# Graph network and mixture of experts: neighbour sums of a node group in two column parts, with 14 count tiles ahead of them

**Profiler page.** The page is one execution under the profiler, slowest core; times in us unless marked ns, Lnnn a source line. Parts: engine busy times, 40 slices in busy tenths (PEclk is TensorE's granted clock), DMA queues, the critical chain, the costliest instruction groups (busy, mean ns, idle before and its releaser), DMA issues.

```text
span 599.1 us, 13929 instructions
## 1 busy us (share of the span) xinstructions
PE 526.3 (88%) x4754; PEld 395.1 (66%) x4755; DVE 453.7 (76%) x982; ACT 281.3 (47%) x539; POOL 283.8 (47%) x240
## 2 busy tenths in 40 slices
PE   5898889899999998999999999861589999999970
PEld 3787879557566665666666665561578887888860
DVE  4888788884689999898989324289798767777772
ACT  3782877432352353336323400354277556565661
POOL 7461332230083256324443533531467777777753
PEclk9999899999999999999999999995799999999995
DMA  8436300300041433233322131792798888888865
GB/s 253 145 92 179 97 1 2 82 1 2 20 122 61 149 122 90 91 119 124 89 87 87 53 103 52 215 380 70 223 300 153 167 152 153 156 155 161 144 102 70
DMA packets 40061, 72.25 MB, mean 121 GB/s; under 512 B 12526, under 2 KB 16756, under 8 KB 39338
## 3 DMA queue, kind: packets, MB, share of 16 engines
q0 software_dynamic: 11840, 26.06, 23.8%
q1 hardware_dynamic: 21327, 31.08, 16.5%
q10 hardware_dynamic: 6834, 14.34, 7.5%
HBM read 43.97 MB, written 29.06 MB: 122 GB/s over the span
## 4 chain that ended last, share of the span: by engine, by line
PE 60%; DVE 21%; DMA 7%; issue 4%; ACT 4%; ACTq 1%; POOL 1%; SPq 0%; POOLq 0%; DVEq 0%; PEldq 0%
PE psum L1559 20%; PE psum L1713 10%; PE psum L1703 10%; PE psum L1598 6%; DVE hot_lo L1152 5%; PE psum L1543 5%; PE psum L1474 4%; DVE hot_key L1152 3%; PE psum L1680 3%; DMA bound_rows<-in_dst,chunk_i 2%; DVE stat L960 1%; DMA x_in<-in_x 1%; DMA dst_i<-in_dst 1%; DMA slot_rows<-edge_pairs,start_i 1%; DMA xt_d<-xt 1%
## 5 line engine op out<-in xcount | busy, mean ns | idle before, releaser
L733 ACT ACTIVATE counts<-psum 128x400 bf16<-128x400 f32 x125 | 61.5, 507 | 124.6 <-PE psum L1543 124.4
L1559 PE MATMUL psum<-counts,z_hi 125*128 125x500 bf16 x400 | 102.0, 376 | 2.8 <-ACT h L760 1.9
L1559 PE MATMUL psum<-counts,z_lo 125*128 125x500 bf16 x400 | 101.5, 376 | 0.0
L1152 DVE TENSOR_TENSOR hot_lo<-iota_lo,lo_w 128x1024 f16<-128x1024 f16 x125 | 99.7, 798 | 0.0
L1152 DVE TENSOR_TENSOR hot_key<-iota_key,key_w 128x800 f16<-128x800 f16 x125 | 80.0, 640 | 25.4 <-PE psum L1543 24.6
L672 POOL DMA_INDIRECT out_x<-y,target_i x47 | 75.1, 1598 | 36.4 <-issue 16.4
L1543 PEld LDWEIGHTS psum<-hot_key,hot_lo 128*128 128x128 f16 x1000 | 55.5, 97 | 25.8 <-issue 3.4
L634 POOL TENSOR_TENSOR xt<-xt_whole,xt 125x512 f16<-125x512 f32 x20 | 47.8, 2392 | 48.2 <-DVE xt L1192 35.4
L1559 PEld LDWEIGHTS psum<-counts,z_lo 125*128 125x128 f16 x400 | 39.3, 98 | 45.8 <-issue 1.1
L919 ACT ACTIVATE he<-psum,eb_col,up_undo 128x128 f32<-128x128 f32 x94 | 42.5, 457 | 55.5 <-PE psum L1703 53.4
L642 POOL TENSOR_TENSOR x_res<-x_res,b_row 125x512 f32<-125x512 f32 x19 | 29.7, 1571 | 81.7 <-DMA x_res<-in_x 81.7
(11 more groups left out here) (274 smaller groups left out, 1112.5 us busy)
## 6 DMA issues: line engine op xcount, KB each, us to landing
out_x<-x SPq DMA_DIRECT2D x20, 224.0 KB
xt_d<-xt SPq DMA_DIRECT2D x20, 224.0 KB
x_res<-in_x SPq DMA_DIRECT2D x19, 224.0 KB
up_raw<-in_L_ffn_W ACTq DMA_DIRECT2D x8, 512.0 KB, 4.0
up_d<-up_split ACTq DMA_DIRECT2D x8, 512.0 KB
w_both<-up_d SPq DMA_DIRECT2D x8, 512.0 KB, 8.0
w_raw<-in_L_ffn_W SPq DMA_DIRECT2D x8, 512.0 KB, 9.2
W_raw<-in_L_gnn_W ACTq DMA_DIRECT2D x2, 1024.0 KB, 5.4
```

Of the source, the lines that this page charges most:

```text
L733: act.activation(counts[:, it % 2, :, place:place + W], psum[:, WIN + w % 2, 0:MW].rearrange("p (w h) -> p h w", w=W), ACT.Copy).then_inc( ...
L1152: ins = dve.tensor_tensor(hot[:, w % RING].rearrange("p s (n two) -> p s n two", two=2), iota[:].rearrange("p (o n two) -> p o n two", o=1 ...
L1559: ins = mm(psum[:, AGG + c, 0:GN], half[:, t, c * 128:(c + 1) * 128], counts[0:P, g % 2, t], start=(t == 0 and n == 0), stop=(t == T - 1 a ...
```

**Starting point.**

- time, median of 3: 605.49 us (601.72, 605.49, 606.5)
- profiled execution: 600.85 us, its span 599.1 us
- mean granted clock of TensorE: 0.962
- busy: TensorE: 526.3 us, 88%
- busy: VectorE: 453.7 us, 76%
- busy: ScalarE: 281.3 us, 47%
- first sums matmul starts: 110.7 us
- last sums matmul starts: 381.6 us

**Computes.**

```python
def gnn(x, src, dst, W1, b1, W2, b2):
    agg = segment_sum(x[src], dst, num_segments=2500)
    h = relu((x + agg) @ W1 + b1)
    return h @ W2 + b2

def ffn(x, Wg, W1, b1, W2, b2):
    gate = softmax(x @ Wg)
    topv, topi = top_k(gate, 2)
    scores = ...                      # topv normalised, placed at topi
    for e in range(8):
        h = gelu(x @ W1[e] + b1[e])
        out = out + (h @ W2[e] + b2[e]) * scores[:, e:e+1]
    return out

x = x + gnn(layernorm(x), ...)
x = x + ffn(layernorm(x), ...)
```

**Change tried.** Two constants are new: `AHEAD_OF_SUMS = 14` and `PARTS`, the windows 0 to 11 and 12 to 24 of a group. The first layer makes 14 windows. Of the other 111 one is made per slot of the rounds, so rounds one to four make 25 each and the fifth makes 11. The sums of a group run as 20 tiles over columns 0 to 239 and then 20 tiles over columns 240 to 499, about 1.6 of these tiles per slot, and each part waits for its own windows alone. SyncE raises `counts_final` once per part. The `flag > 0` branches are not taken with these inputs.

```diff
--- before.py
+++ after.py
@@ -40,6 +40,8 @@
 G = 5
 GN = N // G
 WG = NW // G
+AHEAD_OF_SUMS = 14
+PARTS = (slice(0, 12), slice(12, WG))
 RING = 4
 NE, H, HC = 8, 256, 2
 DE = D + NE
@@ -375,7 +377,14 @@
             return n if n <= NE else None
 
         def counted(t):
-            return WG * max(t - FLAG_AT, 0) // (T - 1 - FLAG_AT)
+            return AHEAD_OF_SUMS * max(t - FLAG_AT, 0) // (T - 1 - FLAG_AT)
+
+        def among_sums(it, j):
+            w = AHEAD_OF_SUMS + WG * (it - 1) + j
+            return range(w, min(w + 1, NW))
+
+        def part_columns(part):
+            return slice(W * PARTS[part].start, W * PARTS[part].stop)
 
         def load_rows(eng, b):
             a, end = BATCHES[b]
@@ -447,8 +456,16 @@
                 for cut in CUTS:
                     sp.dma_start(x_res[cut, q], x[(4 * g + q) * P:(4 * g + q + 1) * P, :][cut]).then_inc(res_in[q], 16)
 
-            def group_counts(n, g):
-                return counts[:, g % 2], counts_d[n, :, :, g * GN:(g + 1) * GN]
+            def group_counts(n, g, columns=slice(0, GN)):
+                return counts[:, g % 2, :, columns], counts_d[n, :, :, g * GN + columns.start:g * GN + columns.stop]
+
+            def close_counts(g, part):
+                sp.wait_ge(S["counts_ready"], WG * g + PARTS[part].stop)
+                with sp.If(flag > 0):
+
+                    sp.dma_start(*group_counts(0, g, part_columns(part))).then_inc(S["counts_in"], 16)
+                    sp.wait_ge(S["counts_in"], 16 * (2 * g + part + 1))
+                sp.sem_inc(S["counts_final"], 1)
 
             def load_expert(e):
                 sp.dma_start(w1_both[e][:], up_d[e]).then_inc(ew_in[e], 16)
@@ -469,7 +486,9 @@
                     sp.wait_ge(S["w_split"], 1)
                     for q in range(4):
                         load_residual(0, q)
-                for g, q in ((it - 3, 3), (it - 2, 0), (it - 2, 1), (it - 2, 2)):
+                for n, (g, q) in enumerate(((it - 3, 3), (it - 2, 0), (it - 2, 1), (it - 2, 2))):
+                    if n == 1 and 0 <= it - 1:
+                        close_counts(it - 1, 1)
                     if 0 <= g:
                         store(g, q)
                         load_residual(g + 1, q)
@@ -479,12 +498,7 @@
                         sp.wait_ge(S["agg_main"], it)
                         sp.dma_start(*group_counts(1, it - 1)).then_inc(S["rest_in"], 16)
                 if it < G:
-                    sp.wait_ge(S["counts_ready"], WG * (it + 1))
-                    with sp.If(flag > 0):
-
-                        sp.dma_start(*group_counts(0, it)).then_inc(S["counts_in"], 16)
-                        sp.wait_ge(S["counts_in"], 16 * (it + 1))
-                    sp.sem_inc(S["counts_final"], 1)
+                    close_counts(it, 0)
 
             sp.dma_start(x_last[:], x[(T - 1) * P:T * P, :]).then_inc(S["eb_in"], 16)
             sp.wait_ge(S["up_out"], 32 * NE)
@@ -833,8 +847,8 @@
                     for m in range(KC):
                         relu_high(g, m)
                 for j in range(WG):
-                    if it < G:
-                        take_counts(WG * it + j)
+                    for w in among_sums(it, j):
+                        take_counts(w)
                     if it == 1 and 8 <= j < 8 + KC:
                         if j == 8:
                             act.wait_ge(S["late_in"], 64)
@@ -1229,8 +1243,8 @@
             for it in range(1, G + 1):
                 g = it - 2
                 for j in range(WG):
-                    if it < G:
-                        one_hots(WG * it + j)
+                    for w in among_sums(it, j):
+                        one_hots(w)
                     if it == 1 and j == 22:
                         gate_constants()
                     for at, back, q in ((4, 1, 3), (9, 0, 0), (14, 0, 1), (19, 0, 2)):
@@ -1544,21 +1558,22 @@
                        start=(k == 0), stop=(k == SL - 1))
                 ins.then_inc(S["win_done"], 1)
 
-            def sums_tile(g, t):
+            def sums_tile(g, part, t):
+                columns = part_columns(part)
                 if t == 0:
-                    pe.wait_ge(S["counts_final"], g + 1)
-                    if g == 0:
+                    pe.wait_ge(S["counts_final"], 2 * g + part + 1)
+                    if g == 0 and part == 0:
                         pe.wait_ge(S["z_ready"], T)
                         pe.wait_ge(S["rows_used"], SL)
-                if g == 0:
+                if g == 0 and part == 0:
                     pe.wait_ge(S["z_lo_ready"], t + 1)
                 for n, half in enumerate((z_hi, z_lo)):
                     for c in range(KC):
-                        if t == 0 and n == 0 and g >= 1:
+                        if t == 0 and n == 0 and g >= 1 and part == 0:
                             pe.wait_ge(S["relu_ready"], 4 * (g - 1) + c + 1)
-                        ins = mm(psum[:, AGG + c, 0:GN], half[:, t, c * 128:(c + 1) * 128], counts[0:P, g % 2, t],
-                                 start=(t == 0 and n == 0), stop=(t == T - 1 and n == 1))
-                if t == T - 1:
+                        ins = mm(psum[:, AGG + c, columns], half[:, t, c * 128:(c + 1) * 128], counts[0:P, g % 2, t, columns],
+                                 start=(t == 0 and n == 0 and part == 0), stop=(t == T - 1 and n == 1 and part == 1))
+                if t == T - 1 and part == 1:
                     ins.then_inc(S["agg_main"], 1)
                     with pe.If(flag > 0):
 
@@ -1639,8 +1654,8 @@
                 if 0 <= g - 1:
                     mlp2(g - 1, 3)
                 for j in range(WG):
-                    if it < G:
-                        window(WG * it + j)
+                    for w in among_sums(it, j):
+                        window(w)
                     if it == 1 and 12 <= j < 12 + KC:
                         turn_w2(j - 12)
                     if it == 1 and j == 17:
@@ -1651,8 +1666,8 @@
                     n = up_slot(it, j) if it < G else None
                     if n is not None and n < NE:
                         up_sums(n, 4 * g + (0, 2, 3)[n % 3])
-                    if j % 5 < 4:
-                        sums_tile(it - 1, j // 5 * 4 + j % 5)
+                    for n in range(2 * T * j // WG, 2 * T * (j + 1) // WG):
+                        sums_tile(it - 1, n // T, n % T)
 
             mlp2(G - 2, 3)
             for q in range(4):
```

**Outcome.** The kernel now needs 2.4% more time.

The changed kernel takes 617.77 us (median of 10 timed executions, 613.61 to 621.47) against 603.21 us for the kernel before (10, 600.27 to 606.50). The ratio is 1.0244, with a 95% interval of 1.0205 to 1.0283: 14.6 us slower. The prediction was 607.5 us, worked out from 605.49 us before, with a range up to 614 us.

What follows compares the result with a forecast made beforehand. The prediction took TensorE to bound the kernel from the late first layer to the last sum. First layer -6, round five +4 and split +4 made +2 us, hence 607.5 us, with a range of 599 to 614 us.

Steps and rivals of the forecast that it cites:

- Split: ... 800 more matmuls cost 3 to 5 us: Sums over five rounds: halving their columns adds 800 matmuls with a small fixed cost each, +4 us in all.
- Rounds two to four keep 25 windows each and gain nothing: Middle rounds: the number of windows made there stays the same, so moving windows brings no gain there.
- First layer, forecast -6 us: First layer: ten windows leave before its last tile, saving 4.7 us and perhaps 1.5 us of idle time.
- the gate store holds it: End of first layer: storing gate_x delays counts_final and the first sum until 110.2 us; earlier half-group readiness gains nothing.
- Round five, forecast +4 us: Fifth round: eleven windows at 0.36 us each land on a full TensorE, +4 us; VectorE has room.
- The rival named, VectorE setting the first layer's pace: First layer: VectorE relief saves 10 us or more, split nearly free, about 598 us; faster by over 1%: 0.15.

**Why the prediction was wrong.**

The prediction summed three terms: 6 us less in the first layer, 4 us more for eleven windows in round five, 4 us more for 800 further matmuls, 607.5 us from the 605.5 us of three executions. The changed kernel took 617.8 us against 603.2 us (10 executions each), 2.4% or 14.6 us slower instead of 2.

**Main cause of the outcome.** At the end of each round TensorE jumps over a branch body that these inputs never need. The doubled sums moved that jump in TensorE's code, and in three of five rounds it became slow (3.6, 2.6 and 3.9 us, against 0.3 to 0.4 us in four rounds before and 2.0 us in one), which fits a fetch of its target's code (in round one a 16 KB transfer of code begins 1.0 us after the branch), while short matmuls left only 1.8 us of queued work ahead of it instead of 2.45. Gaps of 1.7, 0.7 and 1.8 us opened. With the branch and its body removed the changed kernel took 608.2 us, 9.6 us less; the same removal from the kernel before brought 0.7 us, inside its noise. Splitting the sums in place cost 9.7 us with the branch and 1.8 us without it. And 144 instructions of shift in the kernel before, with full-width sums, made four of its branches last 3.6 to 4.5 us and the kernel 1.4% slower, though some 2.6 us of that arose before the rounds. Of the 9.6 us, 4.2 are these gaps, 1.1 one more gap without a releaser in round five, and some 2.8 are an estimate from the mean granted clock, which rose from 0.951 to 0.955. That the gaps bring the half clock is not shown: when 48 instructions of shift made the branches of the changed kernel short in rounds one, two and five, and that of round four slow (4.0 us, a gap of 2.1), the kernel took 615.7 us, only 2.1 us less, and its mean granted clock was 0.949.

Point by point:

- **The step that failed was "Split: ... 800 more matmuls cost 3 to 5 us".** It counted only columns and a fixed part per matmul. As such it was even too high: the sums of rounds three and four, at full clock but for one stretch in the second layer, grew by 0.5 us each, which is some 2.5 us in five rounds; a pair of 240 and 260 columns took 0.214 us against 0.211 us for 500, 3 ns more. (The line through 0.211 us at 500 columns and 0.112 us at 256 leaves 8 ns per matmul, not the 6 that the prediction read; the measured 3 ns is below both.) What it left out is that twice as many instructions move everything behind them in the code and halve the time that a queued matmul covers.
- **The second failure was "Rounds two to four keep 25 windows each and gain nothing".** They did not stay the same: they grew by 2.1, 4.2 and 2.1 us. Before, the slots with the second layer's matmuls held no sums tile; the change spread 1.6 half-width tiles over every slot. With the old slots put back rounds three and four took 57.7 and 57.2 us instead of 63.8 and 59.9, TensorE's waits for VectorE there fell from 8.3 to 1.4 us, and the kernel took 610.4 us, 7.3 us less, although rounds one and two grew by 1.6 and 2.8 us. The kernel before had 4.4 us of these waits, so the change added 3.9 us of them; the rest of the growth in rounds three and four is the sums and one stretch of half clock. Both edits at once were not run, so it is open how far the 9.6 and the 7.3 us overlap.
- **First layer, forecast -6 us: measured a third less.** The last tile ended 5.2 us earlier, but the first sum started only 3.95 us earlier. The prediction had seen that the gate store holds it; it had not seen that the store itself would take 3.38 us instead of 2.17, for which no run shows a cause. With `counts_final` raised ahead of the store the first sum started at 104.2 us and the kernel was 2.6 us faster (4 executions, 612.4 to 616.2 us).
- **Round five, forecast +4 us: the windows' term held.** 88 window matmuls took 4.1 us there, by the distance between starts, against 0.3 us for 8 before. The round's other 3.6 us are the gap at its end (1.8), one in the second layer (1.1) and 1.0 us more for the sums, less 0.3 in small parts.
- **The clock was in no term.** In the profiled executions the rounds held four stretches of 3.4 us at 1.2 GHz against one before: three more, 1.7 us each, 5 us. A part of this is the luck of one execution: by the mean granted clock of the timed ones, 0.951 against 0.954, the clock is worth some 2 us, an estimate. Of the changed kernel's four, one began 0.6 us after the 2.5 us wait for `counts_final`, one behind the gap of round one; both were gone with nothing but the branch removed, though the first wait stayed, so not every such stretch is explained by one gap.
- **The rival named, VectorE setting the first layer's pace, did not come about:** VectorE fell to 5.7 of 10 us there, and the end of the first layer moved by 5.2 us, not by 10.

Left open: why the changed kernel without the branch is still 0.6% above the one before. The 1.8 us of the split and the slots' shape are candidates, as its waits for VectorE in rounds three and four still take 7.6 us against 4.4 before; they weren't measured on top of each other.

**What to carry to other kernels.**

A count of instructions is a cost beside their durations: ask of every branch that the engine jumps over where it stands in that engine's code and how much queued work lies ahead of it, and keep bodies that are hardly ever needed short or out of the stream. When the page shows "issue" idle time right behind a branch, take the branch out of both kernels and compare before blaming the work around it. Where the clock of single profiles differs, hold it against the granted clock of all timed executions before counting stretches. And when work is spread evenly over slots, look first at what the uneven pattern had kept apart.

**What the runs showed of the hardware.**

- A jump over 320 instructions of TensorE took 0.3 to 0.4 us or up to 4.5 us, by how many instructions had been executed since the last 16 KB transfer of code: 2.6 us or more in all fifteen cases at 190 and above. One case at 81 took 4.2 us; the transfer of code ahead of it had begun late, after 341 instructions, and it isn't explained further. The Trainium skill, Runtime: NRT & Kernel Launch, section Instruction fetch mechanics, says that code is refilled in blocks of 16 KB (256 instructions) and that a taken branch to a target outside the two pages held forces a fetch before execution goes on. The traces agree but for the case at 81: a skip of 320 with 190 behind it makes 510, about two pages of 256.
- A matmul with its weight load cost 0.1025 us at 240 columns, 0.111 us at 260 and 0.211 us at 500. The Trainium skill, TensorE: Matmul & The Clock Gate, section Back-to-back issue gap, gives columns over 2.4 plus 2.5 ns at the full clock for an isolated matmul; by that the estimates are 0.1025, 0.111 and 0.211 us, and these streams of pairs kept that spacing. For such a stream the same section has 81 ns at 128 columns and 131 ns at 512; the 211 ns measured here at 500 differ from that, and the measurement decides.
- Moving the code of the rounds by 144 instructions, with the same work in them, came with a time 1.4% longer: in the profiled executions 6.8 us arose in the rounds and 2.6 us ahead of them, where the warming matmuls had been exchanged. Comparing two versions of a kernel with such branches compares their layouts too.
